# The last node stage of a graph network by pairs of node blocks, with the first norm partly folded into the weights behind it

## The diff under test

The last stage takes two blocks a step on every engine (`group=2`), which makes the lags count pairs. The first feed-forward layer multiplies each weight tile with both blocks at once, 256 wide, into two PSUM banks, and the gelu takes both blocks in one instruction for each of 4 chunks. The even block's value and skip products come before the first feed-forward layer of the pair before, the odd block's behind it. The second layer's output moves to the bank of the skip products, so these wait until VectorE has read it. The first norm is split: ScalarE writes the normed rows without gain and bias, `w_f1` is multiplied by the gain once, its bias product is added to `b_f1` once, `b1` is added to the row of `b_ff2`, and VectorE multiplies the gain in for the residual alone. The last norm's scaling moves to ScalarE as well. VectorE's one list becomes four, one after the other.

```diff
             return [slot_buffers(n) for n in (6, 2, 1, 1)]
         nrow, nacc, nsum, nres = slot_buffers(D), slot_buffers(D + 1), slot_buffers(D + 1), slot_buffers(D + 1)
-        at_T = used[0]
+        at_T, at_T2 = used[0], used[0] + U // 2 * 4 * P
         nT, nT2, nden = slot_buffers(4, P), slot_buffers(4, P), slot_buffers(HEADS)
         def of_pair(at, b, m, chunks=4):
...
             return w % 2 == 1 or w == NW - 1
+        def up_ps(w, b, f):
+            bank = 4 * (b // 2) + 1 + 2 * (f // 2)
+            return ps[:, bank, f % 2 * D:f % 2 * D + (w % 2 + 1) * P].rearrange("p (h n) -> p h n", n=P)
         def m_ps(w, b):
             return ps[:, b // 2 * 4, 0:(w % 2 + 1) * P].rearrange("p (h n) -> p h n", n=P)
...
-            pipeline(sp, (n2_load, -2), (n2_load_again, 1), (n2_store, 6))
+            pipeline(sp, (n2_load, -2), (n2_load_again, 1), (n2_store, 4), group=2)
...
             def n2_x2_bias(w, b, k):
-                pool.wait_ge(n2["x2"], w + 1)
+                pool.wait_ge(n2["scaled"], NW + w + 1)
                 after(pool, roots2[1][0], w - U + 1)
-                pool.tensor_tensor(nup[b][:, :], nx2[b][:, :], rows1[:, BF2, :], ALU.add).then_inc(n2["up"], 1)
+                pool.tensor_tensor(nup[b][:, :], natt[b][:, :], rows1[:, BF2, :], ALU.add).then_inc(n2["up"], 1)
             def n2_x1_bias(w, b, k):
-                pool.wait_ge(n2["load"][b], loaded2(b, k + 1))
+                pool.wait_ge(n2["again"][b], again2(b, k))
                 pool.tensor_tensor(nagain[b][:, :], nagain[b][:, :], rows1[:, B2, :], ALU.add).then_inc(n2["end"], 1)
-            pipeline(pool, (n2_skip, -1), (n2_x1_bias, 4), (n2_x2_bias, 2), (root(roots2[1]), 4), (root(roots2[0]), 1),
-                     (root(roots2[2]), 5))
+            def root_even(w, b, k):
+                if w % 2 == 0:
+                    root(roots2[0])(w, b, k)
+            def root_odd(w, b, k):
+                if w % 2 == 1:
+                    root(roots2[0])(w, b, k)
+            pipeline(pool, (root(roots2[1]), 2), (root_even, 0), (root(roots2[2]), 3), (n2_x2_bias, 1), (root_odd, 0), (n2_x1_bias, 2),
+                     (n2_skip, -1), group=2)
         @block.scalar
...
                    .then_inc(n2["xc"], 1)
             def n2_gelu(w, b, k):
-                wait(n2["u"], w + 1)
-                for m in range(4):
-                    i = act.activation(nT2[b][:, m, :], ps[:, 2 * b + 1, m * P:(m + 1) * P], ACT.Gelu_apprx_tanh,
-                                       bias=b_f1[:, m:m + 1])
-                i.then_inc(n2["g"], 1)
-            pipeline(act, (n2_T, 0), (n2_gelu, 3), (n2_x2T, 2))
+                if not ends_pair(w):
+                    return
+                wait(n2["u"], w // 2 + 1)
+                for f in range(4):
+                    act.activation(of_pair(at_T2, b, f)[:, 0:w % 2 + 1, :], up_ps(w, b, f), ACT.Gelu_apprx_tanh,
+                                   bias=b_f1[:, f:f + 1]).then_inc(n2["g"], 1)
+            def n2_norm3(w, b, k):
+                wait(n2["centre"], NW + w + 1)
+                wait(n2["store"][b], 16 * k)
+                act.activation(nres[b][:, 0:D], nend[b][:, :], ACT.Identity, scale=norm_end[3][b][:, 0:1],
+                               bias=nden[b][:, 2:3]).then_inc(n2["res"], 1)
+            def n2_norm1(w, b, k):
+                wait(n2["centred"], NW + w + 1)
+                act.activation(nx2[b][:, :], natt[b][:, :], ACT.Identity, scale=norm_att[3][b][:, 0:1],
+                               bias=nden[b][:, 3:4]).then_inc(n2["x2"], 1)
+            pipeline(act, (n2_T, 0), (n2_x2T, 1), (n2_gelu, 1), (n2_norm3, 4), (n2_norm1, 0), group=2)
         @block.vector
...
             v.drain().then_inc(s_begun, 1)
             v.wait_ge(s_pairs, 2)
             v.tensor_copy(last_int[:, :], ps[0:1, 3, 0:P])
+            v.wait_ge(s_wcp, 2)
+            v.tensor_tensor(b_f1[:, :], b_f1[:, :], ps[:, 5, 0:4], ALU.add)
             v.drain().then_inc(s_tab, 1)
             v.wait_ge(s_iota, 2)
...
             edge(L0)
             end_phase(v, 2)
+            for m in range(2):
+                v.tensor_scalar(w_f1[:, m, :], w_f1[:, m, :], g1_b1[:, 0, m:m + 1], None, ALU.mult)
+            v.tensor_tensor(rows1[:, BF2, :], rows1[:, BF2, :], rows1[:, B1, :], ALU.add)
             def moments(h, b, norm):
...
                 v.tensor_scalar(nsum[b][:, :], nacc[b][:, :], nden[b][:, 1:2], None, ALU.mult).then_inc(n2["mean"], 1)
                 yield
+            def n2_bias(w, b, k):
                 v.wait_ge(n2["skip"], w + 1)
                 v.scalar_tensor_tensor(nskip[b][:, :], rows1[:, BV, :], nsum[b][:, D:D + 1], nskip[b][:, :],
                                        ALU.mult, ALU.add)
+                yield
             def n2_attended(w, b, k):
                 v.wait_ge(n2["lin"], w + 1)
...
             def n2_norm1(w, b, k):
                 _, rstd_ready, _, mv, _, rstd = roots2[0]
-                v.scalar_tensor_tensor(nx2[b][:, :], natt[b][:, :], mv[b][:, 0:1], rows1[:, G1, :], ALU.subtract, ALU.mult)
+                v.wait_ge(rstd_ready, w + 1)
+                v.scalar_tensor_tensor(nden[b][:, 3:4], mv[b][:, 0:1], -1.0, rstd[b][:, 0:1], ALU.mult, ALU.mult)\
+                 .then_inc(n2["centred"], 1)
                 yield
-                v.wait_ge(rstd_ready, w + 1)
-                v.scalar_tensor_tensor(nx2[b][:, :], nx2[b][:, :], rstd[b][:, 0:1], rows1[:, B1, :], ALU.mult, ALU.add)\
-                 .then_inc(n2["x2"], 1)
+            def n2_scale(w, b, k):
+                v.wait_ge(n2["x2"], w + 1)
+                v.tensor_tensor(natt[b][:, :], nx2[b][:, :], rows1[:, G1, :], ALU.mult).then_inc(n2["scaled"], 1)
+                yield
+            def n2_attended_even(w, b, k):
+                if w % 2 == 0:
+                    yield from n2_attended(w, b, k)
+            def n2_attended_odd(w, b, k):
+                if w % 2 == 1:
+                    yield from n2_attended(w, b, k)
             def n2_forward(w, b, k):
                 v.wait_ge(n2["f"], w + 1)
                 v.wait_ge(n2["up"], w + 1)
-                v.tensor_tensor(nffn[b][:, :], nup[b][:, :], ps[:, 2 * b, 0:D], ALU.add)
+                v.tensor_tensor(nffn[b][:, :], nup[b][:, :], ps[:, 2 * b + 1, 0:D], ALU.add).then_inc(n2["read"], 1)
                 yield from moments(nffn[b][:, :], b, roots2[1])
             def n2_norm2(w, b, k):
...
                 yield
                 v.wait_ge(rstd_ready, w + 1)
                 v.wait_ge(n2["end"], w + 1)
+                after(v, n2["res"], w - U + 1)
                 v.scalar_tensor_tensor(nend[b][:, :], nffn[b][:, :], rstd[b][:, 0:1], nagain[b][:, :], ALU.mult, ALU.add)
                 yield from moments(nend[b][:, :], b, roots2[2])
-            def n2_norm3(w, b, k):
-                after(v, n2["store"][b], 16 * k)
-                normal(nres[b][:, 0:D], nend[b][:, :], w, b, roots2[2]).then_inc(n2["res"], 1)
+            def n2_centre(w, b, k):
+                _, rstd_ready, _, mv, _, rstd = roots2[2]
+                v.wait_ge(rstd_ready, w + 1)
+                v.scalar_tensor_tensor(nden[b][:, 2:3], mv[b][:, 0:1], -1.0, rstd[b][:, 0:1], ALU.mult, ALU.mult)\
+                 .then_inc(n2["centre"], 1)
                 yield
-            pipeline(v, [(n2_forward, 4), (n2_mean, 0), (n2_norm1, 2), (n2_norm2, 5), (n2_norm3, 6), (n2_weights, -1), (n2_attended, 1)])
+            pipeline(v, [(n2_norm1, 1), (n2_centre, 4), (n2_mean, -1)], [(n2_forward, 2), (n2_bias, 0)],
+                     [(n2_attended_even, 0), (n2_norm2, 3), (n2_scale, 1)], [(n2_attended_odd, 0), (n2_weights, -2)], group=2)
         @block.tensor
...
             i.then_inc(s_pairs, 1)
             pe.wait_ge(s_w, 16 * N_WEIGHTS)
             mm(ps[:, 7, 0:DM], w_edge[:, :], w_et[:, :]).then_inc(s_wcp, 1)
+            for f in range(4):
+                for m in range(2):
+                    i = mm(ps[:, 5, f:f + 1], w_f1[:, m, f * P:(f + 1) * P], g1_b1[:, 1, m:m + 1], m == 0, m == 1)
+            i.then_inc(s_wcp, 1)
             pe.wait_ge(s_begun, 2)
             mm(ps[0:1, 3, 0:P], last_pair[:, 0:1], ident[:, :]).then_inc(s_pairs, 1)
             pe.wait_ge(s_tab, 1)
...
             def n2_lin(w, b, k):
                 pe.wait_ge(n2["tc"], w + 1)
+                if w >= U:
+                    pe.wait_ge(n2["read"], NW + w - U + 1)
                 for m in range(4):
                     i = mm(ps[:, 2 * b + 1, 0:D], nT[b][:, m, :], (w_v1 if m < 2 else w_s1)[:, m % 2, :], m == 0, m == 3)
                 i.then_inc(n2["lin"], 1)
...
                 i.then_inc(n2["xt"], 1)
             def n2_up(w, b, k):
+                if not ends_pair(w):
+                    return
                 pe.wait_ge(n2["xc"], w + 1)
                 for f in range(4):
                     for m in range(2):
-                        i = mm(ps[:, 2 * b + 1, f * P:(f + 1) * P], w_f1[:, m, f * P:(f + 1) * P], nT[b][:, m, :],
```

(31 more changed lines are left out.)

## The computation

```python
x = layer_norm(x + out + linear(x, ws, bs), g1, b1)
ffn = linear(jax.nn.gelu(linear(x, w_ff1, b_ff1)), w_ff2, b_ff2)
x = layer_norm(x + ffn, g2, b2)
return x
...
x = _layernorm(x + _L1_gnn_ref(...), axis=-1)
```

## Baseline

| | |
|---|---|
| time, median of 3 (range) | 5090.07 us (5073.7 to 5091.13) |
| the profiled execution's own time | 5079.0 us |
| its span in the trace | 5077.3 us, mean granted TensorE clock 0.906 |
| whole span, busy: TensorE, weight loads, VectorE, ScalarE, GpSimd | 75%, 62%, 75%, 59%, 65% |
| 4850 to 4900 us (last stage), busy of 50 us: TensorE, VectorE, ScalarE, GpSimd | 45.86, 44.03, 16.50, 28.95; granted clock 1.00 |
| last edge work to first transpose of the last stage | at 4724 to 4731 us |
| last pieces of the chain that ended last | TensorE until 5068 us, then VectorE, GpSimd |

### One profiled run, no edit

One profiled execution on the slowest core, in us unless ns is written; L12 is line 12 of the kernel. 1 busy time (PEld: TensorE's weight loads), 2 busy tenths in 40 slices (PEclk: granted clock), 3 DMA queues, 4 the chain that ended last, 5 costly groups with the idle time before them and its releaser, 6 DMA issues.

```text
span 5077.3 us, 105844 instructions
## 1 busy us (share of the span) xinstructions
PE 3813.6 (75%) x23291; PEld 3124.8 (62%) x23291; DVE 3805.3 (75%) x12902; ACT 3000.5 (59%) x6997; POOL 3303.9 (65%) x3637
## 2 busy tenths in 40 slices
PE   7677677777677777776767788787887788788898
PEld 4566566666566665664546666666666666666787
DVE  4888888888888888886746666676666666666688
ACT  1667677666676666673335665665665665566332
POOL 2776677776776776761367677777776667675355
PEclk9899888988899888888988998999898899989999
DMA  7777777777777777773468888888888888887222
GB/s 225 212 205 203 204 207 202 204 203 204 204 204 204 203 206 203 202 195 84 123 178 218 223 225 229 223 231 226 227 225 219 222 219 227 222 222 197 71 78 68
DMA packets 774180, 996.11 MB, mean 196 GB/s; under 512 B 189568, under 2 KB 559488, under 8 KB 773552
## 3 DMA queue, kind: packets, MB, share of 16 engines
q10 hardware_dynamic: 394272, 443.81, 32.2%
q0 software_dynamic: 150224, 410.39, 30.2%
q1 hardware_dynamic: 229056, 135.14, 9.9%
HBM read 862.98 MB, written 125.90 MB: 195 GB/s over the span
## 4 chain that ended last, share of the span: by engine, by line
DMA 19%; PE 16%; ACT 15%; DVE 15%; ACTq 14%; issue 12%; DVEq 5%; POOL 3%; POOLq 1%; SPq 0%
DMA acc_d<-acc 17%; PE ps L1377 15%; ACT oh L750 8%; ACTq L827 4%; ACT place L738 4%; ACTq L730 3%; DVE rows L1009 3%; ACTq L725 3%; DMA dst_row<-in_dst_row 2%; POOL rows L637 2%; DVE score L1021 2%; DVE acc L1174 1%; DVE prod L1033 1%; DVEq L1233 1%; ACT place L743 1%
## 5 line engine op out<-in xcount | busy, mean ns | idle before, releaser
L637 POOL DMA_INDIRECT rows<-kv_d,src_all x1564 | 1532.9, 980 | 722.3 <-issue 460.3
L637 POOL DMA_INDIRECT rows<-x_d,src_all x1564 | 1484.4, 949 | 610.8 <-issue 436.1
L1377 PE MATMUL ps<-place 128*128 128x256 bf16 (+2 forms) x10560 | 1306.9, 273 | 149.4 <-DVE score L1021 64.0
L1377 PEld LDWEIGHTS ps<-place 128*128 128x128 bf16 (+1 forms) x10560 | 1150.7, 139 | 372.5 <-DVE score L1021 85.8
L1377 PE MATMUL ps<-rows,oh 128*128 x3520 | 919.2, 412 | 130.6 <-issue 114.4
L750 ACT ACTIVATE oh<-iota_row,rel 128x128 f32<-128x128 f32 x2640 | 833.3, 388 | 179.5 <-issue 81.0
L738 ACT ACTIVATE place<-dst_row,node_tab 128x512 f32<-128x512 int32 (+1 forms) x880 | 614.0, 709 | 423.6 <-DMA acc_d<-acc 287.3
L1033 DVE SCALAR_TENSOR_TENSOR prod<-rows,ps 128x256 f32<-128x256 f32 x1760 | 637.4, 418 | 300.5 <-PE ps L1377 201.4
L1377 PEld LDWEIGHTS ps<-rows,oh 128*128 128x128 f32 x3520 | 686.3, 203 | 235.7 <-issue 138.6
L743 ACT ACTIVATE place<-place,ones 128x512 f32<-128x512 f32 (+1 forms) x880 | 635.2, 722 | 173.4 <-issue 118.2
L1377 PE MATMUL ps<-msg,oh 128*128 128x132 f32 x3520 | 502.0, 289 | 225.9 <-DVE msg L1149 124.4
(11 more groups left out here) (217 smaller groups left out, 4069.2 us busy)
## 6 DMA issues: line engine op xcount, KB each, us to landing
dst_row<-in_dst_row ACTq DMA_DIRECT2D x880, 256.0 KB
place<-q_d ACTq DMA_DIRECT2D x440, 192.8 KB
acc_d<-acc ACTq DMA_DIRECT2D x440, 128.5 KB
ea<-in_ea SPq DMA_DIRECT2D x440, 128.0 KB
acc_d<-acc ACTq DMA_DIRECT2D x440, 66.0 KB
place<-q_d ACTq DMA_DIRECT2D x440, 64.0 KB
rows<-kv_d,src_all POOLq DMA_INDIRECT x1564
rows<-x_d,src_all POOLq DMA_INDIRECT x1564
```

Of the source, the lines that this page charges most:

```text
L637: pool.indirect_dma_start(out=L.rows[:, t % SLOTS, j, 0:D], out_offset=None, in_=L.table, in_offset=bass.IndirectOffsetOnAxis(ap=src_all[: ...
L1377: return pe.matmul(out_, lhsT=lhsT, rhs=rhs, start=first, stop=last)
```

## A guess before measuring

TensorE and one wait were taken to bound the last stage. Of 36 us without idle time half was to be lost, leaving 19, less about 4 for filling and preparations: 15 to 20 of 5090, so 5072 us, range 5050 to 5093.

## Timing with the edit

New time over old: 1.0029, so close to no change.

The changed kernel takes 5098.49 us (median of 42 runs, 5087.47 to 5128.2); the kernel before, in as many runs beside it, takes 5083.79 us (5066.5 to 5095.98). The ratio is 1.0029 with a 95% interval of 1.0022 to 1.0036: slower by 0.3%, some 15 us. The profiled execution took 5104.21 us, its span is 5102.5 us with a mean granted clock of 0.888.

The account below looks back on a forecast made before the run.

Parts of the forecast that it names:

- TensorE's work: Last stage: wider products save 0.06 us a block; without idle time about 5.95 us a block, 36 us over 49.
- the loss of 0.8 us a pair: Last stage: waits within a pair's turn lose about 0.8 us a pair, half of the expected gain.
- The wait of 0.56 us: Last stage: TensorE's transposes wait 0.56 us for VectorE's mean; making the means a step ahead can give it back.
- VectorE loses 1.74 us a block for 0.75 us of smaller work: VectorE in the last stage sheds 673 + 586 + 480 ns a block for an estimated 0.75 us of smaller work.
- Three waits: First layer waits for ScalarE's copies, second for two gelus, next transposes for the odd block's late norm; 0.8 us a pair.
- The sum: Last stage gains about 0.4 us a block, 19 us; about 4 us of costs leave 15 to 20 of 5090.
- Filling, draining and preparations cost 4 us: Coarser filling and draining, and preparations at the start and between the layers, cost about 4 us.
- The way to the other side: Loop from odd block's product through VectorE, GpSimd, ScalarE to TensorE: over 13.9 us a pair, 5105 us; no own chance.

## Afterwards

### Why the prediction was wrong

The prediction was 5072 us, faster by 15 to 20 us, in a range of 5050 to 5093; the change made the kernel slower by 0.3%, and 5098.49 us lies above the range.

The main cause: before the change, TensorE's work and one short wait for VectorE set the pace of the last stage, 6.69 us a block. After it, the pace is set by a chain through VectorE's four lists and GpSimd that takes 13.94 us a pair, while TensorE's own work takes 11.75. GpSimd's three additions of bias rows make this chain longer than TensorE's work. With them cut to one column a turn took 11.75 us and the kernel 0.9938 of before (0.9917 to 0.9958); the same cut in the kernel before changed nothing, 1.0000 (0.9988 to 1.0013). Of the chain, 0.74 us a pair hang on one place in GpSimd's list, more than the 0.56 us by which the turn grew: the root of the odd block's first norm stands behind two of the additions. With that root ahead of them, and nothing else changed, a turn took 13.20 us and the kernel 0.9996 (0.9986 to 1.0007).

The step that failed is the loss of 0.8 us a pair, which was to leave half of the gain. It measured 2.19 us. Two turns of 5.95 us and this loss made 12.7 us a pair; 13.94 were measured, and 1.24 us in each of 24.5 pairs make 30 us. From 18 us faster, as forecast, to 15 us slower is 33 us. Behind it stands the price of VectorE's new small instructions: 0.75 us a block was reckoned, at lengths that they do not have beside GpSimd's additions.

Point by point:

- *TensorE's work.* Nearly nothing saved by the wider products, and about 5.95 us a block without any idle time: right. With the additions cut short a pair took 11.75 us, 5.88 a block, and the ratio of 0.9938 is some 31 us, where 36 were reckoned without idle time.
- *The wait of 0.56 us can be given back.* Right in itself, the means are made a step ahead. But it was exchanged for a wait of 2.0 us a pair.
- *VectorE loses 1.74 us a block for 0.75 us of smaller work.* The product with the gain took 0.42 us, which leaves 0.33 of the estimate for the two products of one element; they took 0.53 and 0.65. The mean rose from 357 to 662 ns. Together that is 1.91 us of new time for 1.74 of old. All of VectorE's durations still summed to less, 6.4 us a block in place of 7.2 (stretches of 200 us), but seven stages in one list had overlapped, and four lists one after the other overlap less: busy time was 6.0 us a block after and 5.9 before. There was no relief. The 0.75 us was not wrong everywhere: where the same small instructions ran block by block in one list, the products took 146 and 147 ns and VectorE, by its busy shares, worked 4.8 us a block, 1.06 less than before, where 0.99 was reckoned.
- *Half of the gain is lost, about 0.8 us a pair.* Three waits were to make it up. Those for ScalarE's copies and for the gelus were not there when the chain was short: TensorE was busy in 100 of 100 us. (The products between the two feed-forward layers are those of one block, 1.72 us and not the 0.87 that was reckoned, and they hide two gelus.) The third, the odd block's norm that comes late, was the real one; it was priced by VectorE's list alone, and GpSimd's order and its additions were left out.
- *The sum.* 0.74 us a block less 0.4 is 0.34, not 0.4. By its own terms the gain was 17 us, and 13 after the 4 us for filling and preparations. This slip points the same way as the miss and is small beside it.
- *Filling, draining and preparations cost 4 us.* Near or somewhat low, from one execution of each kernel: 3.6 us ahead of the first turn and 1.6 us behind the last full pair, and the first projection at the start of the kernel began 1.1 us later (35.30 in place of 34.19 us).
- *The way to the other side.* It was named nearly as it came: a loop from the odd block's product through VectorE, GpSimd and ScalarE makes a pair take over 13.9 us, and the time is 5105 us. The measured ratio times the 5090 us from which it was reckoned is 5105. It was not given a chance of its own: 5105 is 0.3% above 5090, so it fell under "within 0.5%" with 63%, together with the forecast itself, and not under the 7% for slower by over 0.5%; the range ended below it. It differs in that neither TensorE nor ScalarE is in the loop: when the value and skip products were freed of their wait for a PSUM bank, a turn of the steady stretch stayed at 13.94 to 13.95 us.
- *The folding.* Done alone, with blocks one by one, it freed VectorE (35 of 50 us busy in place of 44) and made the kernel slower, 1.0022 (1.0010 to 1.0034). The freed time was off the path, and one of GpSimd's additions came beside the mean that TensorE waits for, 580 ns in place of 357; that this is the cause is read from the timeline and not tested by itself.
- *More drained rounds.* VectorE empties its queue after each round of a list, 15 times a pair where it had been 10. Two fewer, with the order that this gives, took 0.31 us off the turn: a part, and not the main one. Moving GpSimd's additions into another engine's free time was not tried, nor this together with the root ahead.

### What to carry to other kernels

When a stage is near balance, sum the new chain across all engines in the order of their lists, each instruction at the length it has beside its neighbours, before counting busy time that is saved. A value that another engine waits for goes ahead of work in the same list that nobody waits for yet; here that one swap was worth 0.7 us of 13.9. A rival that is named gets a chance of its own, and the range reaches to it or says why not; here it gave 5105 us and the range ended at 5093. And a wait that stands in front of the engine that had been the bottleneck is not yet the cause: follow who is late for it.

### What the runs showed of the hardware

In these traces a VectorE instruction with two inputs in SBUF that met one of GpSimd's additions of 256 columns ended about when an addition did, even if it had one element: in the profile after, one such product ran to 4885.37 us and the addition beside it to 4885.36. A product of one element took 153 ns with the additions cut short and 653 ns beside them, and 716 ns in the kernel with the freed bank; the additions took 640 to 730 ns. Products 256 columns wide grew too: in the kernel before, the first step of the second norm took 816 ns, and 479 with the additions cut short. The Trainium skill's page "SBUF — State Buffer", section "Who interferes with whom", says that such an instruction contends with a GpSimd one that reads SBUF, by an exclusive lock, and that one with at most one SBUF input outside the two-port modes does not. This case's traces agree: beside the same additions the aggregation of a norm and the step after it, each with one input, took 0.18 and 0.15 us, and the product right behind them 0.59. The page also says that a tensor_scalar can enter a two-port mode, when its operands meet the conditions, and so contend; the mean, 347 ns alone and 662 beside the additions, fits that.

The granted clock, 1.00 all through the steady stretch before, fell for moments in the profile after, behind TensorE's usual wait of 2.0 us. It was 0.97 in the windows of 4900 to 4950 and 5000 to 5050 us, where TensorE had been busy 43 of 50 us, and 0.50, the level of 1.2 GHz, from 5005.2 to 5006.5 us. Most turns with the same wait kept 1.00. The three turns with such moments took 15.16, 14.56 and 15.04 us in place of 13.95, 2.9 us together; as an estimate from these, that is at most a quarter of the 12.3 us lost in the turns of this execution. With the additions cut short, where TensorE had no idle time, the turns took 11.75 to 11.76 us. How much of the median time hangs on the clock was not tried.
